# A fused attention and mixture-of-experts kernel on one core: the loads of the raw sums move between the two halves of the score stacks, and the second normalization, the routing and the scatter move four heads back

## The chip, the cores and the metric

The kernel runs on one core of a Trainium2 chip. A core has five engines that run their own instruction streams and meet only at semaphores: TensorE (PE, matrix products into the eight PSUM banks), VectorE (DVE), ScalarE (ACT), GpSimd (POOL) and SyncE (SP), which here only issues DMAs. The metric is the device time of one launch in microseconds. It was run three times: median 698.74 us, 696.1 to 700.15.

## The reference

`x` and `ctx` are 32 x 64 x 256 in float32. The layer norm of `x` attends to `ctx` (keys and values at once). The 64 channels are the contracted axis, 8 for each of 8 heads, so each of the 32 batches has eight 256 x 256 score matrices. Behind it come a second layer norm, a router (top 4 of 16 experts) and the experts.

```python
qh = q.reshape(B, h, dq, Lq); kh = k.reshape(B, h, dq, Lk); vh = v.reshape(B, h, dv, Lk)
qk = jnp.einsum('bhdq,bhdl->bhql', qh, kh) * scale
ret = jnp.einsum('bhql,bhdl->bhdq', _softmax(qk), vh).reshape(B, Dv, Lq)
...
logits = x @ router_weight.T + router_bias
top_val, top_idx = jax.lax.top_k(logits, TOP_K)          # 4 of 16, then softmax over the 4
gate_up = einsum('th,ehd->etd', x, gate_up_proj) + gate_up_proj_bias[:, None, :]
glu = gate * sigmoid(gate * 1.702)                       # gate <= 7, up in [-7, 7]
out = (einsum('etd,edh->eth', (up + 1.0) * glu, down_proj) + down_proj_bias) * router_scores
...
x = x + tanh(g_xattn) * gamma * attention(layernorm(x), ctx, ctx)
x = x + tanh(g_ffn) * moe(layernorm(x))
```

## The kernel before

The 2048 rows of `x` are 16 tiles of 128 rows; a tile is two batches with eight attention heads each, so 16 heads. The first part of the kernel (to about 390 us) is a software pipeline over steps t = -2 to 20. In a step every engine goes through 16 positions (`at` = 0 to 15), one for each head of tile t; below, "head 4" is position 4 of a step. All orders are written out by hand: an engine does what stands at a position in the order of the code, and stages of other tiles are hung on positions with a lag. `s.on(3)` or `s.tile(3)` is work on tile t - 3, `s.on(-2)` on tile t + 2. Every wait is on a semaphore, and a waiting instruction holds up all that stands behind it on its engine or queue.

The way of a tile u through the steps:

- Steps u - 2 and u - 1: first normalization (DVE: `bn_stats` L732, `bn_aggr` L736, variance L745; POOL: power -1/2 in `rstd`; DVE: `qf` L756), then queries and keys are split into three bfloat16 parts each (ACT L571 to L580, POOL L503 to L518). SP copies the parts in 12 DMAs (`stack_load`, L300, six for each side) into the stack of the tile, on which the score products run; a stack has four slots.
- Step u: for each head PE makes the scores (L897) and DVE their row maxima (L713). Two PSUM banks take turns, so the scores of head g wait for the maximum of head g - 2. The maxima are split by POOL (`mpart`, L476 and L477), transposed by PE (L948, head 2 of step u + 1) and copied into the stack.
- 27 heads behind the scores, PE makes the transposed scores (L890), ACT their exponential (L562), and five heads later PE the product with the values (L880, eight products at two of every four heads: 0, 1, 4, 5, 8, 9, 12, 13).
- Step u + 2, head 14: ACT copies the sums of the tile (numerators and denominators) out of PSUM (L611), and SP stores them in DRAM (`sums_out`, L316, the last thing of SP's step).
- Step u + 3: SP waits for that store and loads the sums in another layout (`sums_in`, L325 and L327); DVE takes the reciprocals of the denominators (L762); SP stores these (`reciprocals_out`, L333) and loads them again, broadcast over partitions (`reciprocals_in`, L342). POOL multiplies and adds to `x` (L527, L528), which gives `x1`.
- Step u + 4: second normalization (DVE `bn_stats` L719, `bn_aggr` L723, L741, POOL `rstd`, DVE `pay` L750), PE transposes (L958), ACT copies `hT` (L616), PE makes the router's logits (L967), DVE routes: sum with the bias, best values, their indices, a one-hot `hot`, counts `pick`, running counts `seen` (L656 to L676).
- Step u + 5: PE ranks (L929, L930), DVE row numbers `slots`, POOL scatters the rows to their experts in DRAM (L484, four indirect DMAs).

SP also loads in each step a tile of `ctx` and one expert's weights `wgu` (512 KB) and `wdn` (256 KB). The second part (from about 400 us) runs the experts over 79 chunks of rows and adds the results up; the change does not touch it.

Of the kernel before, what the change touches and what calls it, by code (L numbers as in the profile page):

```python
# [39 lines left out]
def flamingo_gated_kernel(nc, x, ctx_in, g_xattn, g_ffn, gamma, router_w, router_b,  # L40
# [31 lines left out]
    with ExitStack() as stack:  # L72
# [55 lines left out]
        rs1 = sb("rs1", [P, 2, 2], F32)  # L128
# [58 lines left out]
        S = {n: sem(n) for n in names}  # L187
# [93 lines left out]
        def _(sp):  # L281
# [62 lines left out]
            def body(s):  # L344
                t = 2 * s.half + s.odd

                if s.on(3):
                    sums_in(t - 3)
                if s.on(3):
                    reciprocals_out(t - 3)  # L350
                if s.on(-1):
                    if t == -1:
                        sp.wait_ge(S["stacks_set"], 2)
                    stack_load(t + 1, 0)
                if s.on(3):
# [70 lines left out]
        def _(pool):  # L426
# [60 lines left out]
            def body(s):  # L487
# [5 lines left out]
                if s.on(1):  # L493
                    max_parts(s.tile(1)[0])
                if s.on(4):
                    u, uh, r = s.tile(4)
                    rstd(rs2, u, r, S["var2"], S["rstd2"])
# [8 lines left out]
                if s.on(-2):  # L506
                    u, uh, r = s.tile(-2)
                    rstd(rs1, u, r, S["var1"], S["rstd1"])
# [35 lines left out]
        def _(act_e):  # L544
            def body(s):
# [7 lines left out]
                if True:  # L553
                    for at in range(PAIRS):
# [91 lines left out]
        def _(dve):  # L646
            nc.vector.memset(PV[:], 0.0)
            def route(s, at):
# [3 lines left out]
                if s.on(4):  # L652
                    done = 9 * u
                    if at == 10:
                        dve.wait_ge(S["logits"], u + 1)
                        nc.vector.tensor_tensor(lg[:], RB[:, 0:E], br[:], ALU.add).then_inc(S["route_link"], 1)  # L656
                    if at == 11:
                        dve.wait_ge(S["route_link"], done + 1)
                        nc.vector.max(best[:], lg[:]).then_inc(S["route_link"], 1)
                    if at == 12:  # L660
# [3 lines left out]
                    if at == 13:  # L664
# [3 lines left out]
                    if at == 14:  # L668
# [4 lines left out]
                    if at == 15:  # L673
# [3 lines left out]
                u, uh, r = s.tile(5)  # L677
                if s.on(5):
                    done = 9 * u + 7
                    if at == 0:  # L680
                        dve.wait_ge(S["route_link"], done)
                        nc.vector.tensor_scalar(pay[:, r, H:PW].bitcast(U32), dst[:], tok_f[:, bass.ds(u, 1)], None, ALU.add)
                    if at == 1:
                        dve.wait_ge(S["ranks"], u + 1)
                        nc.vector.tensor_tensor(slot_base[:], RB[:, E:2 * E], e_region, ALU.add).then_inc(S["route_link"], 1)
                    if at == 2:
                        dve.wait_ge(S["route_link"], done + 1)
                        nc.vector.tensor_tensor(tmp[:], hot[:], slot_base[:].unsqueeze(1).to_broadcast([P, TOPK, E]),
                                                ALU.mult).then_inc(S["route_link"], 1)
                    if at == 3:  # L690
                        dve.wait_ge(S["route_link"], done + 2)
# [3 lines left out]
            def body(s):  # L695
# [9 lines left out]
                for at in range(PAIRS):  # L705
# [10 lines left out]
                    if s.on(4) and at == 0:  # L716
# [3 lines left out]
                    if s.on(4) and at == 1:  # L720
# [3 lines left out]
                    if s.on(-2) and at == 5:  # L724
# [8 lines left out]
                    if s.on(-2) and at == 6:  # L733
# [4 lines left out]
                    if s.on(4) and at == 2:  # L738
# [3 lines left out]
                    if s.on(-2) and at == 7:  # L742
# [3 lines left out]
                    if s.on(4) and at == 4:  # L746
# [12 lines left out]
                    if s.on(3) and at == 4:  # L759
# [99 lines left out]
        def _(pe):  # L859
# [40 lines left out]
            def body(s):  # L900
                t = s.tile(0)[0]
                for at in range(PAIRS):
# [22 lines left out]
                    if at == 0 and s.on(5):  # L925
# [24 lines left out]
                    if at == 6 and s.on(4):  # L950
# [9 lines left out]
                    if at == 9 and s.on(4):  # L960
# [97 lines left out]
```

## Time and profile before

| | us |
|---|---|
| median of the three runs | 698.74 |
| profiled execution | 688.56 |
| its span, first to last instruction | 686.7 |
| steps 3 to 14 (store of tile 0's sums to that of tile 12's) | 60.94 to 316.65 |
| step 15 | 316.65 to 332.80 |
| TensorE busy, over the span | 531.9 (77%) |
| VectorE busy | 457.7 (67%) |
| ScalarE busy | 271.6 (40%) |
| GpSimd busy | 241.6 (35%) |

Busy times are shares of the whole span, over parts with different limits; what matters for a change in the steps is who waits for whom there. The profile also gives the clock that TensorE was granted, as a share of 2.4 GHz: it is 1.00 or 0.50 at any moment, and a mean over a stretch lies between.

### The profile page before, as it was taken

How to read it: one execution, taken by the hardware profiler on the slowest of the kernel's cores; microseconds unless marked ns; L12 is line 12 of the kernel's file. 1: busy time of each engine (PE TensorE's matmuls, PEld its weight loads, DVE VectorE, ACT ScalarE, POOL GpSimd, SP SyncE). 2: the span in 40 equal slices, each digit the busy share in tenths (PEclk: the TensorE clock that was granted, in tenths of full speed). 3: DMA queues.
4: the chain of work that ended last, by engine and by line, in shares of the span. 5: the costliest groups of instructions: out<-in, count | busy, mean ns of one | idle time of the engine just before them, and what ended most of it. 6: DMA issues, size and time to landing. Idle time of an engine off the chain costs nothing.

```text
span 686.7 us, 13237 instructions
## 1 busy us (share of the span) xinstructions
PE 531.9 (77%) x3188; PEld 240.7 (35%) x3189; DVE 457.7 (67%) x1275; ACT 271.6 (40%) x626; POOL 241.6 (35%) x331
## 2 busy tenths in 40 slices
PE   0677687777778787789885189999999999999700
PEld 0112122222222222222222136566665655666400
DVE  3767556666667666566423457887878777878668
ACT  2137445455455555455552023333333333333200
POOL 8222213455345443362433503323332323333300
PEclk9999657788566655665755589999999999999955
DMA  2686334454344453453534422232222222222089
GB/s 78 161 248 185 109 112 133 138 149 147 103 144 150 140 148 85 138 160 123 196 126 157 157 67 88 86 89 67 85 78 86 77 72 94 88 79 81 7 289 322
DMA packets 89244, 86.59 MB, mean 126 GB/s; under 512 B 15961, under 2 KB 79472, under 8 KB 89200
## 3 DMA queue, kind: packets, MB, share of 16 engines
q1 hardware_dynamic: 81248, 68.48, 33.8%
q0 software_dynamic: 6864, 17.32, 6.9%
q8 instruction: 21, 0.34, 0.2%
q10 hardware_dynamic: 1088, 0.26, 0.2%
q14 instruction: 23, 0.19, 0.1%
HBM read 46.94 MB, written 28.19 MB: 109 GB/s over the span
## 4 chain that ended last, share of the span: by engine, by line
PE 45%; DMA 19%; SPq 17%; DVE 10%; issue 5%; ACT 2%; POOL 2%; DVEq 0%; ACTq 0%; POOLq 0%
PE bank L999 18%; SPq L300 10%; PE bank L1018 9%; DMA att_raw<-area 9%; PE bank L880 6%; DMA work<-att_raw 5%; PE bank L890 5%; DVE xs L853 3%; DVE mx L713 3%; PE bank L1009 2%; PE bank L1028 2%; SPq L342 2%; SPq L327 1%; DMA yd<-work,idxc 1%; PE bank L967 1%
## 5 line engine op out<-in xcount | busy, mean ns | idle before, releaser
L713 DVE TENSOR_REDUCE mx<-bank 128x2 f32<-128x512 f32 x256 | 172.6, 682 | 65.0 <-PE bank L897 63.2
L562 ACT ACTIVATE work<-bank 128x512 f32<-128x512 f32 x256 | 151.7, 600 | 149.8 <-PE bank L890 144.3
L890 PE MATMUL bank<-area 64*128 64x256 bf16 x512 | 125.2, 352 | 65.1 <-DVE mx L713 42.6
L999 PE MATMUL bank<-wgu,work 128*128 x316 | 149.1, 594 | 2.4 <-ACT work L629 1.6
L537 POOL DMA_INDIRECT yd<-work,idxc x79 | 77.4, 979 | 180.3 <-DVE work L836 174.3
L897 PE MATMUL bank<-area 62*128 62x256 bf16 x512 | 128.7, 356 | 9.6 <-DMA area<-work 6.2
L880 PE MATMUL bank<-work 128*32 128x256 f32 x1024 | 118.4, 549 | 0.7 <-ACT work L562 0.7
L890 PEld LDWEIGHTS bank<-area 64*128 64x128 bf16 x512 | 35.3, 104 | 180.5 <-ACT work L562 103.1
L1018 PE MATMUL bank<-wdn,work 128*128 x316 | 83.1, 386 | 1.8 <-ACT work L641 1.6
L484 POOL DMA_INDIRECT xd<-pay,slots x64 | 64.7, 1011 | 19.0 <-issue 12.9
L826 DVE TENSOR_TENSOR work<-bank,area 128x512 f32<-128x512 f32 x79 | 54.7, 692 | 21.6 <-PE bank L999 15.0
L999 PEld LDWEIGHTS bank<-wgu,work 128*128 128x128 f32 x316 | 53.9, 190 | 42.9 <-issue 41.1
L629 ACT COPY work<-bank 128x256 f32<-128x256 f32 x79 | 29.4, 372 | 94.5 <-PE bank L1009 82.7
L635 ACT ACTIVATE work<-work 128x256 f32<-128x256 f32 x79 | 34.8, 440 | 70.4 <-DVE work L828 70.4
L1018 PEld LDWEIGHTS bank<-wdn,work 128*128 128x128 f32 x316 | 53.9, 190 | 9.5 <-issue 4.0
L897 PEld LDWEIGHTS bank<-area 62*128 62x128 bf16 x512 | 34.8, 106 | 23.5 <-DVE mx L713 13.8
L1009 PEld LDWEIGHTS bank<-ident,work 128*128 128x128 f32 x158 | 22.2, 141 | 42.6 <-issue 42.6
L467 POOL TENSOR_TENSOR rs<-rs,minus_half 128x1 f32<-128x1 f32 x32 | 18.1, 564 | 50.9 <-DVE rs L741 45.7
L880 PEld LDWEIGHTS bank<-work 128*32 128x32 f32 x1024 | 23.9, 129 | 34.1 <-issue 22.4
L762 DVE RECIPROCAL work<-work 128x32 f32<-128x32 f32 x16 | 5.6, 352 | 44.7 <-DMA work<-att_raw 44.7
L842 DVE SCALAR_TENSOR_TENSOR work<-work 128x256 f32<-128x256 f32 x79 | 33.5, 425 | 2.7
L503 POOL TENSOR_TENSOR area<-area,work 128x256 f32<-128x256 f32 x16 | 10.6, 663 | 69.8 <-ACT work L571 69.8
(135 smaller groups left out, 560.5 us busy)
## 6 DMA issues: line engine op xcount, KB each, us to landing
area<-work SPq DMA_DIRECT2D x192, 64.0 KB, 2.0
work<-xd SPq DMA_DIRECT2D x79, 136.0 KB, 2.1
wgu<-in_L_ffn_gate_up_proj SPq DMA_DIRECT2D x16, 512.0 KB, 4.1
area<-yd SPq DMA_DIRECT2D x16, 512.0 KB, 8.3
wdn<-in_L_ffn_down_proj SPq DMA_DIRECT2D x16, 256.0 KB, 4.5
att_raw<-area SPq DMA_DIRECT2D x16, 256.0 KB, 4.5
area<-_L_ffn_gate_up_proj_bias SPq DMA_DIRECT2D x8, 512.0 KB, 5.9
xd<-zpay SPq DMA_DIRECT2D x4, 544.0 KB, 5.8
```

The costliest lines, as they stand in the source:

```text
L300: sp.dma_start(stk[n::DH, slot, side], parts[:, u % 2, part]).then_inc(stk_in[slot], 16)
L484: nc.gpsimd.indirect_dma_start(out=xd, out_offset=IndexOnAxis(slots[:, r, k:k + 1], 0), in_=pay[:, r], in_offset=None).then_inc(sc_out[r], 16)
L537: nc.gpsimd.indirect_dma_start(out=yd, out_offset=IndexOnAxis(idxc[:, slot:slot + 1], 0), in_=ysb[:, slot], in_offset=None, bounds_check=T ...
L562: nc.scalar.activation(prob[:, n % HEADS], ST[n % 2][:], ACT.Exp, scale=SCALE).then_inc(S["exp_ready"], 1)
L713: nc.vector.tensor_reduce(mx[:, t % 2, to:to + 2], S1[at % 2][:].rearrange("p (c l) -> p c l", c=2), AX.X, ALU.max).then_inc(S["max_ready" ...
L826: link(nc.vector.tensor_tensor(gub[:, slot % 2].rearrange("p f two -> p (f two)"), GU[slot % 2][:], bias_gu[:, e], ALU.add))
L880: ins = nc.tensor.matmul(PV[32 * strip:32 * (strip + 1), b * L:(b + 1) * L], vt_flat[:, u % 2, c, at:at + 4 * DH], prob[:, n % HEADS, c * ...
L890: return nc.tensor.matmul(ST[n % 2][:, c * L:(c + 1) * L], stk[lo:lo + 64, u % 4, 1, h, c * P:(c + 1) * P], stk[lo:lo + 64, u % 4, 0, h], ...
L897: return nc.tensor.matmul(S1[g % 2][:, c * L:(c + 1) * L], stk[lo:lo + MROW, u % 4, 0, h, c * P:(c + 1) * P], stk[lo:lo + MROW, u % 4, 1, ...
L999: ins = nc.tensor.matmul(GU[slot % 2][:], xT[:, slot % 2, c * P:(c + 1) * P], wgu[:, e, c], start=(c == 0), stop=(c == HC - 1))
L1009: ins = nc.tensor.transpose(XTB[:, c * P:(c + 1) * P], xt[:, slot, c * P:(c + 1) * P], ident[:])
L1018: ins = nc.tensor.matmul(YB[slot % 2][:, 0:H], actT[:, slot % 2, c * P:(c + 1) * P], wdn[:, e, c], start=(c == 0), stop=(c == HC - 1))
```

## The change

In SP's step, `sums_in` moves from the front to a place between the two sides of the stacks, `reciprocals_out` from ahead of the stacks to behind them, and `reciprocals_in` from between the sides to behind the loads of context and weights. DVE's reciprocal moves from head 4 to 9. The second normalization, the routing, the ranks and the row numbers move four heads back on DVE and PE (logits three, from head 9 to 12), and the copy `hT` on ACT from head 7 to 11; DVE's routing now runs over into the next step, and POOL's scatter waits accordingly. The first normalization's statistics move from heads 5, 6, 7 to 2, 3, 5, and POOL takes its power -1/2 first.

```diff
             def body(s):
                 t = 2 * s.half + s.odd
-                if s.on(3):
-                    sums_in(t - 3)
-                if s.on(3):
-                    reciprocals_out(t - 3)
                 if s.on(-1):
...
                     stack_load(t + 1, 0)
                 if s.on(3):
-                    reciprocals_in(t - 3)
+                    sums_in(t - 3)
                 if s.on(-1):
                     stack_load(t + 1, 1)
+                if s.on(3):
+                    reciprocals_out(t - 3)
...
                     sp.dma_start(wdn[:, t], down[t].rearrange("(c p) f -> p c f", p=P)).then_inc(S["w_in"], 16)
+                if s.on(3):
+                    reciprocals_in(t - 3)
...
-                        if at == 7 and s.on(4):
+                        if at == 11 and s.on(4):
                             u = s.tile(4)[0]
                             act_e.wait_ge(S["h_T"], u + 1)
...
-                    if s.on(4) and at == 0:
+                    if s.on(4) and at == 4:
                         u, uh, r = s.tile(4)
                         dve.wait_ge(S["x1_ready"], u + 1)
...
-                    if s.on(-2) and at == 5:
+                    if s.on(-2) and at == 2:
...
-                    if s.on(3) and at == 4:
+                    if s.on(3) and at == 9:
                         u, uh, r = s.tile(3)
                         dve.wait_ge(nd_in[r], 48 * (uh + 1))
...
-                    if at == 0 and s.on(5):
+                    if at == 4 and s.on(5):
                         u, uh, r = s.tile(5)
                         pe.wait_ge(S["route1"], u + 1)
...
-                    if at == 6 and s.on(4):
+                    if at == 10 and s.on(4):
...
-                    if at == 9 and s.on(4):
+                    if at == 12 and s.on(4):
                         u = s.tile(4)[0]
                         pe.wait_ge(S["h_T_copied"], u + 1)
```

What SyncE issues in a step in the middle of the run, from one store of raw sums to the next; before:

```order
L316 DMA att_raw<-area 128x2x256
L325 DMA work<-att_raw 128x1x32
L327 DMA work<-att_raw 64x1x256 x2
L333 DMA rden_dram<-work 128x32
L300 DMA area<-work 16x8x256 x6
L342 DMA work<-rden_dram 64x1x256 x2
L300 DMA area<-work 16x8x256 x6
L366 DMA area<-in_ctx 128x256
L369 DMA wgu<-in_L_ffn_gate_up_proj 128x2x512
L370 DMA wdn<-in_L_ffn_down_proj 128x2x256
L316 DMA att_raw<-area 128x2x256
```

and in the change (lines 364 to 368 are the old 366 to 370):

```order
L316 DMA att_raw<-area 128x2x256
L300 DMA area<-work 16x8x256 x6
L325 DMA work<-att_raw 128x1x32
L327 DMA work<-att_raw 64x1x256 x2
L300 DMA area<-work 16x8x256 x6
L333 DMA rden_dram<-work 128x32
L364 DMA area<-in_ctx 128x256
L367 DMA wgu<-in_L_ffn_gate_up_proj 128x2x512
L368 DMA wdn<-in_L_ffn_down_proj 128x2x256
L342 DMA work<-rden_dram 64x1x256 x2
L316 DMA att_raw<-area 128x2x256
```

The six DMAs of side 0 now stand ahead of the loads of the sums (L325, L327), and the store and load of the reciprocals (L333, L342) behind side 1.

What VectorE does from the counts `pick` on, ahead of TensorE's ranks; before, this is heads 14, 15 and 0:

```order
L713 TENSOR_REDUCE mx<-bank 128x2
L671 TENSOR_REDUCE pick<-hot 128x16
L672 TENSOR_TENSOR tmp<-hot,iota_f 128x64
L713 TENSOR_REDUCE mx<-bank 128x2
L675 TENSOR_TENSOR seen<-seen,pick 128x16
L676 TENSOR_REDUCE dst<-tmp 128x16
L713 TENSOR_REDUCE mx<-bank 128x2
```

and in the change heads 2, 3 and 4:

```order
L713 TENSOR_REDUCE mx<-bank 128x2
L732 BN_STATS st<-xs 128x6
L674 TENSOR_REDUCE pick<-hot 128x16
L675 TENSOR_TENSOR tmp<-hot,iota_f 128x64
L713 TENSOR_REDUCE mx<-bank 128x2
L736 BN_AGGR mv<-st 128x2
L678 TENSOR_TENSOR seen<-seen,pick 128x16
L679 TENSOR_REDUCE dst<-tmp 128x16
L713 TENSOR_REDUCE mx<-bank 128x2
```

Two instructions of the first normalization have come in ahead of `seen`, for which the ranks wait.

What ScalarE does from head 7 to head 13 of a step, where L571, L574, L577 and L580 are the casts of the split; before:

```order
L571 CAST work<-area 128x256
L616 COPY hT<-bank 128x256
L562 ACTIVATE work<-bank 128x512 x3
L574 CAST work<-area 128x256
L562 ACTIVATE work<-bank 128x512
L577 CAST work<-area 128x256
L562 ACTIVATE work<-bank 128x512 x2
L580 CAST work<-area 128x256
```

and in the change:

```order
L571 CAST work<-area 128x256
L562 ACTIVATE work<-bank 128x512 x3
L574 CAST work<-area 128x256
L562 ACTIVATE work<-bank 128x512
L577 CAST work<-area 128x256
L616 COPY hT<-bank 128x256
L562 ACTIVATE work<-bank 128x512 x2
L580 CAST work<-area 128x256
```

The copy `hT` has moved from head 7 to behind the cast of head 11.

## Rows read from the trace of the kernel before

**Rows 1.** Busy us by stretch (instructions): PE, PEld, DVE, ACT, POOL; PE's clock, DMA share, GB/s

```profile
105.83:126.45 20.62, 13.67 (x135) 4.68 (x135) 13.66 (x41) 11.47 (x24) 9.17 (x13) 0.83 0.45 135
230.29:252.16 21.87, 18.15 (x141) 5.80 (x142) 13.52 (x37) 11.15 (x24) 9.40 (x14) 0.60 0.45 132
252.16:274.73 22.57, 18.25 (x141) 5.81 (x139) 14.12 (x40) 11.47 (x25) 9.71 (x14) 0.58 0.43 126
316.65:332.80 16.15, 14.51 (x141) 4.76 (x137) 12.98 (x36) 10.21 (x21) 6.42 (x9) 0.79 0.56 179
...
60.94:316.65 255.71, 197.43 (x1662) 64.62 (x1658) 162.52 (x441) 135.08 (x284) 104.73 (x154) 0.68 0.45 133
```

**Rows 2.** Timeline of SP from 209 us: start, us, line, what, count

```profile
209.99 0.37 SPq L316 DMA_DIRECT2D att_raw<-area  x1
214.23 0.56 SPq L325 DMA_DIRECT2D work<-att_raw  x1
214.84 1.28 SPq L327 DMA_DIRECT2D work<-att_raw  x2
...
218.76 3.81 SPq L300 DMA_DIRECT2D area<-work  x6
...
224.06 4.56 SPq L300 DMA_DIRECT2D area<-work  x6
```

**Rows 3.** Waits of SP, 60.94 to 316.65: total us, times, longest

```profile
SPq L325 <- DMA att_raw<-area: 53.0, 12, 5.2
```

**Rows 4.** Waits of PE, the same stretch

```profile
PE bank L890 <- DVE mx L713: 39.7, 46, 4.8
PE bank L890 <- DMA area<-work: 14.9, 8, 4.1
```

**Rows 5.** Timeline of PE: in brackets the idle time before, and its releaser

```profile
209.76 0.37 PE L890 MATMUL bank<-area 64*128 64x256 bf16 x1 [0.48 <-DVE mx L713]
...
210.65 0.19 PE L929 MATMUL bank<-pick,before 128*128 128x16 bf16 x1 [0.28 <-DVE seen L675]
...
230.21 0.27 PE L890 MATMUL bank<-area 64*128 64x256 bf16 x1 [1.77 <-DMA area<-work]
...
233.85 0.31 PE L948 MATMUL bank<-identb,mpart 128*64 128x128 bf16 x1
```

**Rows 6.** Waits of DVE, 60.94 to 316.65

```profile
DVE work L762 <- DMA work<-att_raw: 27.5, 12, 4.8
DVE st L719 <- POOL xs L528: 10.7, 7, 1.7
```

**Rows 7.** Timeline of DVE from 217 us

```profile
217.94 0.35 DVE L762 RECIPROCAL work<-work 128x32 f32<-128x32 f32 x1 [0.82 <-DMA work<-att_raw]
...
218.75 0.41 DVE L732 BATCH_NORM_STATS2 st<-xs 128x6 f32<-128x256 f32 x1
219.08 0.68 DVE L713 TENSOR_REDUCE mx<-bank 128x2 f32<-128x512 f32 x1
219.67 0.17 DVE L736 BATCH_NORM_AGGREGATE mv<-st 128x2 f32<-128x6 f32 x1
```

**Rows 8.** Timeline of ACT from 220 us

```profile
220.18 0.38 ACT L616 COPY hT<-bank 128x256 f32<-128x256 f32 x1
...
224.53 0.60 ACT L562 ACTIVATE work<-bank 128x512 f32<-128x512 f32 x1
225.02 0.41 ACT L577 CAST work<-area 128x256 bf16<-128x256 f32 x1
```

**Rows 9.** Chain that ended last, behind the last store: start, us, what

```profile
369.18 3.39 DMA att_raw<-area
...
378.81 2.59 DMA work<-rden_dram
```

**Rows 10.** Timeline of POOL at 211 us

```profile
211.47 0.73 POOL L527 TENSOR_TENSOR work<-work 128x256 f32<-128x256 f32 x1
```

**Rows 11.** The page's DMA issues: line, count, KB each, median us to landing

```profile
wdn<-in_L_ffn_down_proj SPq DMA_DIRECT2D x16, 256.0 KB, 4.5
```

More of the change, by code:

```diff
@@ L494, in body @@
                     max_parts(s.tile(1)[0])
+                if s.on(-2):
+                    u, uh, r = s.tile(-2)
+                    rstd(rs1, u, r, S["var1"], S["rstd1"])
                 if s.on(4):
@@ L505, in body @@
                     scatter_rows(s, (1,))
-                if s.on(-2):
-                    u, uh, r = s.tile(-2)
-                    rstd(rs1, u, r, S["var1"], S["rstd1"])
                 if s.on(-2):
@@ L653, in route @@
                     done = 9 * u
-                    if at == 10:
+                    if at == 14:
                         dve.wait_ge(S["logits"], u + 1)
                         nc.vector.tensor_tensor(lg[:], RB[:, 0:E], br[:], ALU.add).then_inc(S["route_link"], 1)
-                    if at == 11:
+                    if at == 15:
                         dve.wait_ge(S["route_link"], done + 1)
                         nc.vector.max(best[:], lg[:]).then_inc(S["route_link"], 1)
-                    if at == 12:
+                u, uh, r = s.tile(5)
+                if s.on(5):
+                    done = 9 * u
+                    if at == 0:
                         dve.wait_ge(S["route_link"], done + 2)
@@ L663, in route @@
                         nc.vector.max_index(tidx[:], best[:], lg[:]).then_inc(S["route_link"], 1)
-                    if at == 13:
+                    if at == 1:
                         dve.wait_ge(S["route_link"], done + 3)
@@ L667, in route @@
                                                 ALU.is_equal).then_inc(S["route_link"], 1)
-                    if at == 14:
+                    if at == 2:
                         dve.wait_ge(S["route_link"], done + 4)
@@ L672, in route @@
                         nc.vector.tensor_tensor(tmp[:], hot[:], k_base, ALU.mult).then_inc(S["route_link"], 1)
-                    if at == 15:
+                    if at == 3:
                         dve.wait_ge(S["route_link"], done + 6)
@@ L676, in route @@
                         nc.vector.tensor_reduce(dst[:], tmp[:].rearrange("p k e -> p e k"), AX.X, ALU.add).then_inc(S["route_link"], 1)
[L677 to L681, printed above, removed]
+                    if at == 4:
+                        dve.wait_ge(S["route_link"], done + 7)
                         nc.vector.tensor_scalar(pay[:, r, H:PW].bitcast(U32), dst[:], tok_f[:, bass.ds(u, 1)], None, ALU.add)
-                    if at == 1:
+                    if at == 5:
                         dve.wait_ge(S["ranks"], u + 1)
                         nc.vector.tensor_tensor(slot_base[:], RB[:, E:2 * E], e_region, ALU.add).then_inc(S["route_link"], 1)
-                    if at == 2:
-                        dve.wait_ge(S["route_link"], done + 1)
+                    if at == 6:
+                        dve.wait_ge(S["route_link"], done + 8)
                         nc.vector.tensor_tensor(tmp[:], hot[:], slot_base[:].unsqueeze(1).to_broadcast([P, TOPK, E]),
                                                 ALU.mult).then_inc(S["route_link"], 1)
-                    if at == 3:
-                        dve.wait_ge(S["route_link"], done + 2)
+                    if at == 7:
+                        dve.wait_ge(S["route_link"], done + 9)
                         with nc.allow_low_precision("whole numbers under 2 ** 24"):
@@ L719, in body @@
                         nc.vector.bn_stats(st2[:], xs[:, u]).then_inc(S["stats2_link"], 1)
-                    if s.on(4) and at == 1:
+                    if s.on(4) and at == 5:
                         u, uh, r = s.tile(4)
@@ L732, in body @@
                         nc.vector.bn_stats(st1[:], xs[:, u]).then_inc(S["stats1_link"], 1)
-                    if s.on(-2) and at == 6:
+                    if s.on(-2) and at == 3:
                         u, uh, r = s.tile(-2)
@@ L736, in body @@
                         nc.vector.bn_aggr(mv1[:, r], st1[:]).then_inc(S["stats1"], 1)
-                    if s.on(4) and at == 2:
+                    if s.on(4) and at == 6:
                         u, uh, r = s.tile(4)
@@ L741, in body @@
                         nc.vector.tensor_scalar(rs2[:, r, 0:1], mv2[:, r, 1:2], EPS, None, ALU.add).then_inc(S["var2"], 1)
-                    if s.on(-2) and at == 7:
+                    if s.on(-2) and at == 5:
                         u, uh, r = s.tile(-2)
@@ L745, in body @@
                         nc.vector.tensor_scalar(rs1[:, r, 0:1], mv1[:, r, 1:2], EPS, None, ALU.add).then_inc(S["var1"], 1)
-                    if s.on(4) and at == 4:
+                    if s.on(4) and at == 8:
                         u, uh, r = s.tile(4)
```

## The prediction, written before the changed kernel was run

> **What bounds the kernel now.** I read the windows by step first, then the timeline and the waits of the queue SyncE, then the waits and timelines of TensorE and VectorE in the same stretch. The stretch that the change touches is steps 3 to 14: from the store of tile 0's raw sums at 60.94 us to that of tile 12 at 316.65, 255.71 us or 21.3 us a step. TensorE is busy for 197.43 us of it and idle for 58.3 [rows 1]. The reader is to see two things there. The same work costs TensorE 13.67 us in a step at a mean granted clock of 0.83 and 18.25 at 0.58: the clock, at 1.2 or 2.4 GHz by turns, matters as much as any wait. And step 15, which loads no stack and splits no tile, takes 16.15 us with only 1.6 us of TensorE idle: this is what a step without the long waits looks like.
>
> SyncE is the engine without slack. After the store at 209.99 it waits 4.2 us for that store, issues three loads to 216.1, can go on when the reciprocal ends at 218.3, issues side 0, the reciprocals and side 1 until 228.6, then context and weights, and stores again at 230.29 [rows 1, 2, 7]: 20.3 us, with two waits in series ahead of the stacks. Over the twelve steps the first of them costs it 53.0 us [rows 3]. Side 1 lands last, and TensorE waits for stacks 14.9 us in all. Its other wait, 39.7 us in 46 pieces, is for the row maxima [rows 4]. A usual piece is 0.48 us [rows 5]; behind the long ones stands VectorE, which is stopped for 27.5 us at the reciprocal by sums that have not landed, once in each of 12 steps [rows 6]. If the other 34 pieces are usual ones (34 x 0.48 = 16.3), the 12 long ones hold 23.4 us. The usual ones make 1.4 us a step, close to the 1.6 idle of step 15.
>
> **The change, part by part.** No instruction is added or taken away; places change.
>
> *SyncE.* Counted from the store of the sums: side 0 is issued by 0.4 + 3.8 = 4.2 us; the wait for the store (longest 5.2 [rows 3]) ends by 5.6; three loads take 1.9, to 7.5; side 1 takes 3.8 to 4.6, to 12.1; landing takes some 1.6 more (issue ended at 228.6, TensorE went on at 230.21 [rows 2, 5]), 13.7. TensorE wants the stack 17 heads after the store, 17.2 us even in a step of 16.15. So the 14.9 us go, with 3.5 us to spare. The raw sums land 3.7 us after the first of their loads is issued (214.23 to 217.94 [rows 2, 7]), at 9.3; VectorE now asks for them 10 heads after the store, behind a maximum and `qf`: 10.1 + 1.0 us in a step of 16.15. So the 23.4 us go too. Removed: 38.3 us. VectorE's wait at `x1` (10.7 us [rows 6]) I count at nothing: it lies under TensorE's transposes and value products of heads 0 and 1; where the full clock takes that cover away, up to 10.7 us more would go. The wait at `qf` that POOL's earlier power shortens lies under value products in the same way.
>
> *Ranks, TensorE head 0 to head 4.* They wait for `seen`. At head 0 TensorE idles 0.48 us for the maximum and 0.28 for `seen`, 0.76 together [rows 5]. At head 4 VectorE has the first normalization's statistics in between as well: 0.33 (from the start of L732 to the next maximum) and up to 0.17 for L736 [rows 7]; against this TensorE has the transpose of the maxima to do, 0.31 [rows 5]. So it idles 0.76 + 0.5 - 0.31 = 0.95 there, where the old head 4 had the usual 0.48 less that transpose, 0.2; head 0 keeps 0.48 and loses 0.28. Net 0.75 - 0.28, some 0.45 us a step; I take 0.4, since at the full clock the pieces are shorter. Bounds: 0 (hidden) and 1.2 (no cover).
>
> *Logits, head 9 to head 12.* They wait for ScalarE's copy `hT`, which now stands at head 11 behind that head's exponential and the cast L577: 0.49 + 0.41 + 0.38 = 1.28 us after the exponential began [rows 8]. TensorE has head 12's scores to do meanwhile, some 0.45, and then waits 0.8 us. Before, two heads lay in between. Bounds 0.4 and 1.0.
>
> *VectorE crowding.* Logit sum, best, index and one-hot leave heads 10 to 13 for 14, 15, 0 and 1, so heads 0 to 9 hold everything else, the second normalization's statistics (0.4 and 0.2, as L732 and L736) with them. At half clock TensorE's work hides this; at the full clock VectorE paces those heads. I charge 0.4 us a step; bounds 0 and 1.1.
>
> *Reciprocals behind the weights.* SyncE issues the broadcast load of the reciprocals after `wgu` and `wdn`. Alone it lands 2.6 us after issue [rows 9]; a store behind weights takes 4.2 us [rows 2] against 3.4 without them [rows 9], 0.8 more. POOL takes the data up 1.5 us after the next store (211.47 [rows 10] against 209.99), so a step and 1.5 us after its own: 21.4 us in a step of 19.9. The reciprocal is done at 10/16 x 19.9 + 1.4 = 13.8; its store and the loads of context and weights take 2.0, the two loads 1.3, and the second lands by 16.4 + 2.6 + 0.8 = 19.8. It is hidden by 1.6 us. The Trainium skill (DMA: Bandwidth & Descriptors, Queues, rings and completion order) speaks against this place: each DMA engine takes descriptors in ring order, and the increment of a semaphore lands only after every earlier write of that engine. The trace agrees as far as the store behind the weights goes, 0.8 us later; by the rule at its hardest, which is rival 2, the sum would be 16.7 - 13 = 4 us.
>
> *Steps 15 to 17* keep the late logits, 3 x 0.8 = 2.4 us lost; the chain behind the last store has its old order.
>
> Sum: 38.3 - 12 x (0.4 + 0.8 + 0.4) - 2.4 = 38.3 - 19.2 - 2.4 = 16.7 us gained. TensorE's busy time I leave at 197.43 / 12 = 16.45 us a step: whether the clock goes up or down is a rival. A step then takes 21.3 - (38.3 - 19.2)/12 = 19.7 us. The sum is made against the profiled execution, 688.56 us (a span of 686.7), which would become 671.9; that one ran 10.2 us under the median of the runs shown, 698.74. From the median: **682 us**.
>
> **The rivals.**
> 1. *The clock rises.* In step 15, without long waits, it was 0.79 and TensorE busy 14.51 us [rows 1]. Were all twelve steps like that, another 12 x 1.94 = 23 us would go: 659. Against it: two new waits a step, at heads 4 and 12.
> 2. *The reciprocals land late.* If the load cannot land before the weights have (4.5 us after `wdn`'s issue [rows 11]) and then needs its own 2.6, it comes at 15.4 + 7.1 = 22.5, 1.1 us after POOL wants it. POOL's parts of the maxima come behind it, and TensorE's transpose at head 2 behind those: 12 x 1.1 = 13 us, 695. For it only that the store behind weights is 0.8 us late; against it that it is no later. The Trainium skill's rule of ring order (same page and section) would give this.
> 3. *The clock falls* (the other side). A step at 0.58 had TensorE busy 18.25 us: 12 x 1.8 = 21.6 us lost, 703.6, slower by 0.7%. The place is the idle at head 4: if the granted clock falls there in each step and the wait at head 12 keeps it down, busy time grows; from about 17.8 us a step (16.45 + 16.7/12) the gain is gone. For it: the step that begins with a wait of 1.77 us at 230.21 [rows 5] shows 0.60 [rows 1]. Against it: the waits removed are longer than those added.
> 4. *It does nothing.* Side 1 still stands behind the wait for the store. If the stacks came late all the same, 699; the 3.5 us to spare speak against it.
>
> **How the numbers follow.** The forecast has 0.50, and its own range from the bounds of the three added costs: all at their worst would be 3.3 us a step and leave nothing, but the crowding is paid at the full clock and the other two weigh at the half, so I take at most 2.3 (35.9 - 27.6 = 8 us gained) and at least 0.4 (31 us): 668 to 691. Rival 1 has 0.20, rival 2 0.12, rival 3 0.13, rival 4 0.05. A measurement of this kernel can tell about 0.5% (3.5 us) from no change. Faster is the forecast and rival 1, 0.70; no change rivals 2 and 4, 0.17; slower rival 3, 0.13. The range goes from just below rival 1, 655, to just under rival 3, 703; it leaves out about half of rival 3 and the tail of rival 1.
>
> **What would show it.** Right: SyncE's wait at the store under 1.5 us, and side 0 issued ahead of it; no TensorE wait for stacks; no VectorE wait at the reciprocal; TensorE waiting for `seen` about 0.5 to 1 us at head 4 and for `hT` about 0.8 at head 12; steps of 19 to 20.5 us with PE busy near 16.5. Wrong: PE busy far from 16.5, at another clock (rivals 1, 3); POOL waiting at L527 in most steps (rival 2); stack waits still there (rival 4).

## The result, and the profile after

The changed kernel ran at a median of 654.80 us (four runs, 651.3 to 656.69) against 697.42 for the kernel before (four runs, 687.55 to 700.15): the medians are 42.6 us apart, where 16.7 were forecast. The ratio 0.9459 (95% interval 0.9338 to 0.958, 5.4% faster) leaves out the two slow runs of the kernel before, 698.74 and 700.15, and stands for 37.4 us. The measured time lies just under the low end of the range (655), 4 us from rival 1 (659).

The profiled execution took 654.37 us (span 652.5, mean clock 0.86). Against the one before (688.56) the 34.2 us less are 38.4 less in steps 3 to 14, 0.9 in step 15 and 2.1 in steps 16 and 17, with 0.7 more ahead of them and 6.5 more behind the last store. There the change adds nothing that shows: 324.1 us behind it here, and as many in e4 below, which has none of the change (317.5 in the trace of before). The windows of the changed kernel answer to [rows 1]: steps 3 to 14 as a whole, the step behind the store at 168.25, the longest one, step 15, and steps 16 and 17 (columns as there).

```profile
61.62:278.92 217.30, 168.13 (x1662) 57.94 (x1658) 165.75 (x434) 134.90 (x284) 103.22 (x152) 0.82 0.54 159
...
168.25:186.14 17.89, 13.04 (x143) 4.70 (x139) 14.22 (x40) 11.38 (x25) 9.66 (x15) 0.90 0.51 152
...
223.51:244.80 21.29, 16.97 (x143) 5.82 (x139) 14.68 (x40) 11.47 (x25) 10.42 (x15) 0.63 0.48 141
...
278.92:294.18 15.26, 11.96 (x141) 4.43 (x137) 13.00 (x36) 10.29 (x21) 6.45 (x9) 1.00 0.40 126
294.18:328.45 34.27, 27.83 (x201) 8.96 (x201) 9.76 (x49) 17.85 (x34) 14.01 (x18) 0.64 0.54 163
```

A step takes 18.1 us instead of 21.3. Of the 38.4 us only 9.1 come out of TensorE's idle time (58.3 to 49.2); 29.3 come out of its busy time (197.43 to 168.13 for the same 1662 products), at a mean clock of 0.82 instead of 0.68. I had left the busy time as it was.

SyncE has become an engine with slack. Before, beside the wait of [rows 3], it had to wait for ScalarE's copy of the sums at the end of only 5 of the 12 steps:

```profile
SPq L316 <- ACT area L611: 4.6, 5, 1.7
```

Its waits in the same stretch of the changed kernel:

```profile
SPq L316 <- ACT area L611: 26.2, 12, 4.6
SPq L333 <- DVE work L762: 21.2, 11, 2.8
SPq L325 <- DMA att_raw<-area: 0.8, 2, 0.7
SPq L342 <- DMA rden_dram<-work: 0.5, 1, 0.5
```

The 53.0 us for the store are 0.8 now. Instead it waits 26.2 us at the end of its step until ScalarE has copied the sums: it is early, not late. One step of its timeline, as in [rows 2], shows the order at work:

```profile
186.14 0.37 SPq L316 DMA_DIRECT2D att_raw<-area  x1
186.61 4.93 SPq L300 DMA_DIRECT2D area<-work  x6
191.64 0.56 SPq L325 DMA_DIRECT2D work<-att_raw  x1
...
193.61 3.80 SPq L300 DMA_DIRECT2D area<-work  x6
199.57 0.34 SPq L333 DMA_DIRECT2D rden_dram<-work  x1
...
201.54 1.31 SPq L342 DMA_DIRECT2D work<-rden_dram  x2
205.70 0.37 SPq L316 DMA_DIRECT2D att_raw<-area  x1
```

Side 1 is issued by 11.3 us after the store (12.1 were worked out); the reciprocals' store waits from 197.4 to 199.57 for VectorE, and behind the last issue at 202.85 the queue stands idle for 2.9 us. TensorE's waits, against [rows 4]:

```profile
PE bank L890 <- DVE mx L713: 16.4, 32, 1.4
PE bank L948 <- POOL mpart L477: 15.6, 8, 3.6
PE bank L929 <- DVE seen L678: 7.4, 10, 0.9
PE bank L890 <- ACT work L562: 4.9, 5, 1.1
PE bank L967 <- ACT hT L616: 4.9, 10, 0.9
```

The stacks (14.9 us) are gone, the waits for the maximum have fallen from 39.7 to 16.4, and none is longer than 1.4. Those for `seen` and `hT` are there as forecast. One that was not is second in size: the split maxima from POOL at head 2, 15.6 us in 8 steps. In the trace of before, `seen` and the split maxima stood at

```profile
PE bank L929 <- DVE seen L675: 1.2, 4, 0.5
PE bank L948 <- POOL mpart L477: 0.9, 2, 0.5
```

VectorE's waits, against [rows 6], show the reciprocal free of the sums and no line for `x1`:

```profile
DVE mx L713 <- PE bank L897: 50.1, 73, 3.2
DVE work L762 <- DMA work<-att_raw: 0.6, 1, 0.6
```

### The profile page after: what moved, and what is told of

It is laid out like the page before. It is cut to its first block, busy times and chain, and to the rows that moved or that the text cites. A ratio compares the mean times of both kernels' runs of the same rounds, so it can differ in the third digit from the quotient of the medians.

```text
span 652.5 us, 13237 instructions
## 1 busy us (share of the span) xinstructions
PE 500.5 (77%) x3188; PEld 235.1 (36%) x3189; DVE 462.4 (71%) x1275; ACT 271.6 (42%) x626; POOL 241.8 (37%) x331
## 4 chain that ended last, share of the span: by engine, by line
PE 56%; DVE 13%; DMA 8%; SPq 7%; issue 6%; POOL 6%; ACT 3%; DVEq 0%; ACTq 0%; POOLq 0%
PE bank L999 21%; PE bank L1018 10%; PE bank L880 9%; PE bank L890 7%; DVE mx L713 5%; SPq L300 4%; DVE xs L853 4%; DMA work<-rden_dram 3%; PE bank L1009 3%; PE bank L1028 2%; POOL xd L484 2%; DMA att_raw<-area 2%; PE bank L967 1%; POOL work L527 1%; POOL xs L528 1%
## 5 line engine op out<-in xcount | busy, mean ns | idle before, releaser
L562 ACT ACTIVATE work<-bank 128x512 f32<-128x512 f32 x256 | 149.8, 600 | 106.9 <-PE bank L890 103.4
L999 PE MATMUL bank<-wgu,work 128*128 x316 | 152.7, 606 | 2.7 <-ACT work L629 2.0
L890 PE MATMUL bank<-area 64*128 64x256 bf16 x512 | 110.6, 318 | 29.6 <-DVE mx L713 19.0
L897 PE MATMUL bank<-area 62*128 62x256 bf16 x512 | 115.7, 326 | 9.6 <-DMA area<-work 6.2
L880 PE MATMUL bank<-work 128*32 128x256 f32 x1024 | 102.8, 482 | 0.1
L890 PEld LDWEIGHTS bank<-area 64*128 64x128 bf16 x512 | 33.7, 100 | 127.0 <-ACT work L562 90.2
L826 DVE TENSOR_TENSOR work<-bank,area 128x512 f32<-128x512 f32 x79 | 54.7, 692 | 25.4 <-PE bank L999 18.1
L484 POOL DMA_INDIRECT xd<-pay,slots x64 | 64.7, 1011 | 19.1 <-issue 12.8
L897 PEld LDWEIGHTS bank<-area 62*128 62x128 bf16 x512 | 33.3, 102 | 22.7 <-DVE mx L713 13.8
L839 DVE TENSOR_TENSOR work<-work 128x256 f32<-128x256 f32 x79 | 33.6, 425 | 2.4 <-ACT work L635 1.5
L836 DVE TENSOR_TENSOR work<-bank,area 128x256 f32<-128x256 f32 x79 | 33.0, 418 | 2.4 <-PE bank L1018 2.4
L880 PEld LDWEIGHTS bank<-work 128*32 128x32 f32 x1024 | 22.4, 120 | 28.5 <-issue 23.8
```

The source lines that it names most:

```text
L484: nc.gpsimd.indirect_dma_start(out=xd, out_offset=IndexOnAxis(slots[:, r, k:k + 1], 0), in_=pay[:, r], in_offset=None).then_inc(sc_out[r], 16)
L562: nc.scalar.activation(prob[:, n % HEADS], ST[n % 2][:], ACT.Exp, scale=SCALE).then_inc(S["exp_ready"], 1)
L826: link(nc.vector.tensor_tensor(gub[:, slot % 2].rearrange("p f two -> p (f two)"), GU[slot % 2][:], bias_gu[:, e], ALU.add))
L880: ins = nc.tensor.matmul(PV[32 * strip:32 * (strip + 1), b * L:(b + 1) * L], vt_flat[:, u % 2, c, at:at + 4 * DH], prob[:, n % HEADS, c * ...
L890: return nc.tensor.matmul(ST[n % 2][:, c * L:(c + 1) * L], stk[lo:lo + 64, u % 4, 1, h, c * P:(c + 1) * P], stk[lo:lo + 64, u % 4, 0, h], ...
L897: return nc.tensor.matmul(S1[g % 2][:, c * L:(c + 1) * L], stk[lo:lo + MROW, u % 4, 0, h, c * P:(c + 1) * P], stk[lo:lo + MROW, u % 4, 1, ...
```

## The experiments

Two theories stood against each other. The clock theory: the new order lets TensorE run more of the time at 2.4 GHz, and that is the gain. The queue theory: before, SyncE's loop of issues and waits set the length of a step whatever the clock, and the gain is that this loop no longer does. The first four kernels tell them apart, and say which part of the change pays; the others take the waits that are left one by one. Each median stands against runs of the kernel before that were timed beside it (695.27 for e1 to e4, 695.03 for e5 to e8, 693.94 for e9 to e12). The last four columns are of steps 3 to 14 in the profiled execution: their length, TensorE's busy time and idle time in them, and its mean granted clock. That execution is the fastest of its runs in e2, e3, e7 and e9 and the slowest in e6, e10 and e11, so small differences of steps between kernels say little.

| | median us | ratio to before | steps | busy | idle | clock |
|---|---|---|---|---|---|---|
| before | 697.42 | 1 | 255.71 | 197.43 | 58.3 | 0.68 |
| the change | 654.80 | 0.9459 [0.9338, 0.958] | 217.30 | 168.13 | 49.2 | 0.82 |
| e1_sync_only | 673.74 | no interval | 241.81 | 189.45 | 52.4 | 0.72 |
| e2_sync_recip | 648.12 | 0.9384 [0.9274, 0.9495] | 210.12 | 162.15 | 48.0 | 0.85 |
| e3_old_sync | 729.82 | 1.0559 [1.046, 1.0659] | 290.85 | 183.74 | 107.1 | 0.72 |
| e4_filler | 690.51 | 0.9961 [0.9915, 1.0008] | 256.28 | 191.60 | 64.7 | 0.82 |
| e5_recip_early | 652.31 | 0.9409 [0.9315, 0.9503] | 220.48 | 173.78 | 46.7 | 0.79 |
| e6_x1_behind | 640.36 | 0.9205 [0.9132, 0.9279] | 212.54 | 170.40 | 42.1 | 0.82 |
| e7_logits13 | 644.35 | 0.9295 [0.9218, 0.9371] | 211.24 | 164.45 | 46.8 | 0.82 |
| e8_logits11 | 662.50 | 0.9513 [0.9411, 0.9616] | 223.38 | 177.65 | 45.7 | 0.77 |
| e9_ranks5 | 644.14 | 0.9286 [0.9243, 0.9329] | 207.04 | 163.75 | 43.3 | 0.84 |
| e10_after_filler | 650.16 | 0.9366 [0.9319, 0.9414] | 218.54 | 174.44 | 44.1 | 0.85 |
| e11_two | 621.58 | 0.8970 [0.8912, 0.9028] | 193.07 | 152.79 | 40.3 | 0.90 |
| e12_three | 619.17 | 0.8917 [0.8874, 0.8961] | 185.22 | 146.48 | 38.7 | 0.95 |

**e1: SyncE's order alone.** The kernel before with the new order of the queue and nothing else.

```diff
-                if s.on(3):
-                    sums_in(t - 3)
-                if s.on(3):
-                    reciprocals_out(t - 3)
...
-                    reciprocals_in(t - 3)
+                    sums_in(t - 3)
...
+                if s.on(3):
+                    reciprocals_out(t - 3)
...
+                if s.on(3):
+                    reciprocals_in(t - 3)
```

> The kernel before with only SyncE's new order; VectorE's reciprocal stays at head 4, the second normalization at head 0. Theory A (the gain is mostly TensorE's clock, which the long waits kept down): the stack waits go, but the sums land about 9 us after their store while VectorE asks for them after 5 to 6 heads, so VectorE stops some 2 to 4 us a step at the reciprocal; clock stays near 0.7, time 685 to 700. Theory B (the gain is SyncE's queue alone, its two round trips ahead of the stacks): most of the gain is already here, 655 to 670.

One run took 659.19 us and three 673.41 to 675.39, so no interval can be given; the profile is of one of the three. The median lies between the ranges of the two theories, the one run in that of theory B. VectorE's wait at the reciprocal:

```profile
DVE work L762 <- DMA work<-att_raw: 25.4, 12, 5.6
```

The stack waits are gone, but the reciprocal still stands at head 4 and stops VectorE in each of 12 steps, as in [rows 6]. SyncE is now free (62.5 us of waiting for ScalarE's copy). This wait is not all that sets the step, though. Two neighbouring steps, at clocks of 0.61 and 0.90 (columns as in [rows 1]):

```profile
203.23:224.98 21.75, 17.84 (x143) 5.69 (x139) 13.95 (x40) 11.28 (x25) 9.54 (x15) 0.61 0.44 132
224.98:242.55 17.57, 13.27 (x143) 4.61 (x139) 13.34 (x40) 11.62 (x25) 9.25 (x15) 0.90 0.56 163
```

TensorE is idle for 3.9 and 4.3 us in them; the 4.2 us between their lengths are busy time. With the queue out of the way the length of a step follows TensorE's clock. The order of the queue by itself gives a part of the gain, 21.5 us by the median and 36 by the single run; which of them is typical stays open.

**e2: SyncE's order and the reciprocal at head 9.** e1 and one number more.

```diff
-                    if s.on(3) and at == 4:
+                    if s.on(3) and at == 9:
                         u, uh, r = s.tile(3)
```

> The kernel before with SyncE's new order and the reciprocal at head 9; second normalization, ranks, routing, first statistics stay where they were. Theory A: no stack wait and no wait at the reciprocal, VectorE still waits for x1 at head 0, 1 to 3 us a step as steps get shorter; clock up to 0.75 to 0.85, 660 to 675, so the shift of the second normalization is worth the smaller part. Theory B: as e1, 655 to 670.

648.12 us, 47 less than before, and less than either theory had: as fast as the whole change, whose interval overlaps (the two were not timed side by side, and the four runs of e2 lie 2.1% apart, 638.37 to 652.2). The second normalization, the routing and the scatter stand where they stood. TensorE's waits:

```profile
PE bank L890 <- DVE mx L713: 18.9, 38, 2.5
PE bank L890 <- ACT work L562: 16.3, 14, 1.9
PE bank L948 <- POOL mpart L477: 8.5, 7, 1.4
PE bank L929 <- DVE seen L675: 4.0, 10, 0.5
```

So the shift of four heads adds nothing that can be measured here. It does what it says, since VectorE waits 26.1 us for `x1` in e2 and not at all in the change; but it brings waits of its own in exchange.

**e3: the change with SyncE's old order.** The diff is e1's, taken back in the changed kernel.

> The changed kernel with SyncE's old order; the reciprocal at head 9 then stands ahead of both sides of the stacks. Both theories: side 0 goes out 4 to 5 heads later than before, stacks late by some 4 us in each step, 720 to 760; TensorE waits 4 us or more a step for stacks. Theory A: clock falls to 0.6 or lower.

729.82 us, 5.6% slower than before. SyncE's waits:

```profile
SPq L333 <- DVE work L762: 70.6, 12, 7.8
SPq L325 <- DMA att_raw<-area: 50.8, 12, 5.4
```

and TensorE's longest sum:

```profile
PE bank L890 <- DMA area<-work: 70.8, 11, 8.9
```

In the old order all twelve stack DMAs stand behind the store of the reciprocals. With the reciprocal at head 9 the queue waits for it up to 7.8 us, and TensorE up to 8.9 for the stacks. Without the new order of the queue the late reciprocal, with the rest of the change around it, costs 35 us; with it, it makes the difference between e1 and e2. The order pays by itself, the late reciprocal only behind it. Both theories had this time; theory A's clock of 0.6 or lower did not come, it is 0.72.

**e4: filler in the kernel before.** Twelve more products in a step at heads 6 and 15.

```diff
+        FILL = {6: 6, 15: 6}
...
+                    if after and s.on(0) and at in FILL:
+                        for _ in range(FILL[at]):
+                            nc.tensor.matmul(MVB[:, L:2 * L], ones[:], ones[:].unsqueeze(1).to_broadcast([P, 2, P]), start=True, stop=True)
```

> The kernel before with twelve extra matmuls a step (six of 128x256 behind head 6 and six behind head 15, into unused columns of a PSUM bank; their results are not used), placed just ahead of TensorE's two long waits. No wait is removed and work is added, 1.3 us a step at the full clock, 2.6 at half. Theory A (the clock): TensorE's clock rises by 0.05 or more, busy time of the real work falls, and the time is under that of the kernel before, 675 to 692. Theory B (waits alone): the same waits, 697 to 715.

The windows view of its steps, and of two single steps:

```profile
60.90:317.18 256.28, 191.60 (x1803) 73.81 (x1802) 162.36 (x443) 136.06 (x284) 105.44 (x156) 0.82 0.45 133
...
148.04:169.55 21.51, 13.28 (x153) 5.67 (x155) 13.89 (x42) 11.79 (x25) 11.52 (x17) 1.00 0.48 140
277.00:298.67 21.67, 18.16 (x153) 6.68 (x152) 13.29 (x37) 10.79 (x24) 7.81 (x12) 0.68 0.46 131
```

and SyncE's wait for the store (L326 is the old L325):

```profile
SPq L326 <- DMA att_raw<-area: 53.0, 12, 5.5
```

The clock rises from 0.68 to 0.82, the value that the change has, and TensorE's busy time falls by 5.8 us although it does 141 products more. The steps take 256.28 us, as before (255.71): the idle time has grown by 6.4. The 53.0 us for the store are the 53.0 of before. And within this one kernel a step at the full clock is as long as one at 0.68, with 4.9 us less of busy time in it. While SyncE's loop (its issues, the two round trips and VectorE's reciprocal) sets the step, the clock buys nothing. The median, 690.51, lies in the range of theory A and under that of B, but its interval includes no change at all; it is the steps that decide, and for the queue theory, as far as the start of the gain goes.

**e5: the reciprocals ahead of context and weights.** In the changed kernel, `reciprocals_in` directly behind `reciprocals_out`.

```diff
                     reciprocals_out(t - 3)
+                if s.on(3):
+                    reciprocals_in(t - 3)
...
-                if s.on(3):
-                    reciprocals_in(t - 3)
```

> The changed kernel with the broadcast load of the reciprocals put back ahead of the loads of context and weights. In its profile POOL waited at L527 for this load 5.8 us in the twelve steps, one 4.3 us piece of it. Theory 1 (hidden, as in the sum): no change, 651 to 659. Theory 2 (rival 2, the reciprocals behind the weights hold POOL and through it the maxima's parts up, 15.6 us of TensorE wait): 640 to 648, and the wait at L948 under 5 us. Against a gain: SyncE now waits for the reciprocals' store ahead of the loads.

652.31 us, as theory 1 had it: no difference from the change that the intervals show. POOL waits 9.9 us at L527 here, and in the change

```profile
POOL work L527 <- DMA work<-rden_dram: 5.8, 2, 4.3
```

TensorE still waits 11.4 us at L948. No cost of the place behind the weights shows; rival 2 is out.

**e6: POOL's products behind the split maxima.** In the changed kernel, `x1` of a tile (L527, L528) goes from the end of POOL's step to behind `max_parts` of the next.

```diff
                     max_parts(s.tile(1)[0])
+                if s.on(4):
+
+                    u, uh, r = s.tile(4)
...
-                if s.on(3):
-
-                    u, uh, r = s.tile(3)
```

The timeline of POOL in the changed kernel shows what it is about:

```profile
185.93 0.99 POOL L484 DMA_INDIRECT xd<-pay,slots  x1 [0.15 <-issue]
187.23 0.96 POOL L484 DMA_INDIRECT xd<-pay,slots  x1 [0.30 <-issue]
188.21 0.73 POOL L527 TENSOR_TENSOR work<-work 128x256 f32<-128x256 f32 x1
189.03 0.72 POOL L528 TENSOR_TENSOR xs<-xs,work 128x256 f32<-128x256 f32 x1
189.69 0.21 POOL L476 CAST mpart<-mx 128x32 bf16<-128x32 f32 x1
189.99 0.24 POOL L477 TENSOR_TENSOR mpart<-mx,mpart 128x32 bf16<-128x32 f32 x1
```

and that of TensorE who waits:

```profile
190.28 0.24 PE L948 MATMUL bank<-identb,mpart 128*64 128x128 bf16 x1 [1.82 <-POOL mpart L477]
...
191.81 0.20 PE L929 MATMUL bank<-pick,before 128*128 128x16 bf16 x1 [0.74 <-DVE seen L678]
```

Ahead of the two small operations on the maxima, POOL has two scatters and the two products of `x1` to do; TensorE, at head 2 since 188.46, waits until 190.28.

> The changed kernel with POOL's two products that make x1 moved behind the next step's parts of the maxima, so that TensorE's transpose of the maxima does not wait for them. Theory 1 (the order on POOL is what makes TensorE wait 15.6 us for the parts): that wait falls under 3 us and the time to 640 to 648. Theory 2 (POOL is late in any case, behind the split and the scatter): the wait stays above 8 us, 651 to 659. VectorE asks for x1 at head 4, so it should not wait for it.

640.36 us, below e5, which was timed beside it, and the wait has shrunk:

```profile
PE bank L929 <- DVE seen L678: 10.5, 10, 1.3
...
PE bank L948 <- POOL mpart L477: 1.3, 4, 0.3
```

That this order made the 15.6 us wait is shown. About half of the 14.3 us comes back at other waits: at `seen` (7.4 to 10.5), for the maximum (16.4 to 19.0) and for the exponentials (4.9 to 6.0).

**e7 and e8: the logits at head 13 and at head 11** instead of 12.

```diff
-                    if at == 12 and s.on(4):
+                    if at == 13 and s.on(4):
```

> The changed kernel with the logits one head later, at 13. TensorE waited 4.9 us for ScalarE's copy hT in the twelve steps. Theory 1 (a wait costs its own length): the wait goes, 648 to 652. Theory 2 (a wait also pulls TensorE's clock down): 640 to 648, with the mean clock of the steps above 0.85. Theory 3 (VectorE paces there): 652 to 657.

> The changed kernel with the logits one head earlier, at 11, so that the one wait for hT is longer by a head's scores, some 0.5 to 1 us a step. Theory 1 (its own length): 6 to 12 us more, 661 to 667. Theory 2 (the clock as well): 667 to 680 with the clock of the steps under 0.78. Theory 3 (hidden, since VectorE paces): under 660.

644.35 and 662.50 us, the one below every run of e5, the other not told apart from it. TensorE's largest wait in e7:

```profile
PE bank L948 <- POOL mpart L477: 19.2, 11, 2.6
```

and two of those in e8:

```profile
PE bank L967 <- ACT hT L616: 14.9, 11, 1.7
...
PE bank L948 <- POOL mpart L477: 6.5, 4, 3.7
```

A head further back the wait for `hT` is gone, a head further forward it is 14.9 us. The idle time hardly differs between the two (46.8 and 45.7), because what TensorE doesn't wait for `hT` it waits for the split maxima. The 12.1 us between their steps are all in the busy time (164.45 and 177.65), at 0.82 and 0.77 of the full clock. The changed kernel shows the same from step to step (windows above): 17.89 us at 0.90 and 21.29 at 0.63, with 4.85 and 4.32 us of idle time. Here, where SyncE no longer sets the step, the clock does pay; the clock theory, wrong for the kernel before, holds this far for the one after. The ranges set down for e7 and e8 do not decide it: e7 has theory 2's time without its clock, e8 theory 2's clock with theory 1's time.

**e9: the ranks at head 5** instead of 4, with the three operations of the row numbers that follow one head later.

```diff
-                    if at == 4 and s.on(5):
+                    if at == 5 and s.on(5):
```

> The changed kernel with TensorE's ranks at head 5 instead of 4, and the three routing instructions behind them one head later too. TensorE waited 7.4 us for seen in the twelve steps. Theory 1 (a wait costs its own length): that wait goes, 645 to 650. Theory 3 (the wait only takes the place of one for the maxima, since VectorE is what is late at heads 2 to 4): the wait for maxima grows by as much, 651 to 658.

644.14 us, with an interval just below that of the change (0.9329 against 0.9338). TensorE has no wait for `seen` any more, its waits for the maximum have not grown (14.8 us), so theory 3 is out, and the steps take 207.04 us.

**e10: filler in the changed kernel,** eight more products in a step at heads 2 and 12.

```diff
+        FILL = {2: 4, 12: 4}
```

> The changed kernel with eight extra matmuls a step (four of 128x256 at head 2 ahead of the transpose of the maxima, four at head 12 ahead of the logits; results not used), where TensorE waits for POOL and for ScalarE. No wait is removed; 0.9 us of work a step is added at the full clock, mostly under these waits. Theory A (with SyncE out of the way the clock is what bounds): clock of the steps up from 0.82 to 0.88 or more, 640 to 650. Theory B (the waits bound it, the clock follows): 653 to 665 whatever the clock.

650.16 us, not told apart from the change and in neither theory's range; the clock is 0.85 instead of 0.82, TensorE does 96 products more, and the steps take 218.54 us instead of 217.30. What the filler costs and what its clock gives can't be told apart in this run; together they are nothing.

**e11 and e12: the places put together,** e6 and e7, and then e9 as well; the diffs are theirs.

> The changed kernel with x1 behind the parts of the maxima on POOL (e6) and the logits at head 13 (e7). If waits cost their own length and the two gains, 14 and 10 us against the changed kernel, add up: 628 to 634. If what is left is paced by VectorE: 634 to 641.

> The same with the ranks at head 5 as in e9. If each of the three waits costs its own length: 622 to 630. If VectorE's work in heads 0 to 9 paces those heads: no better than e11, 630 to 641.

621.58 and 619.17 us, both below every range set down for them. The two gains together are 33 us where 25 would be their sum (14.4 and 10.5), and the clock of the steps is 0.90 and 0.95: with these waits gone more than their own length went. e12 is the fastest version by its median, 10.8% under before; its interval overlaps that of e11. Its steps in the windows view:

```profile
59.82:245.04 185.22, 146.48 (x1662) 53.80 (x1658) 158.55 (x434) 134.40 (x284) 103.07 (x152) 0.95 0.62 186
```

and TensorE's waits in them:

```profile
PE bank L890 <- DVE mx L713: 29.2, 48, 3.0
PE bank L890 <- ACT work L562: 8.1, 17, 0.7
```

A step is 15.4 us at 0.95 of the full clock. VectorE is busy for 158.55 of 185.22 us, more than TensorE, and most of TensorE's idle time is for the row maxima: VectorE looks like what is next, which no run has tried.

## Why the prediction was right, and where it was short

**Right.** The two waits that were to go went, at the places named: the stacks from 14.9 us to none, the reciprocal from 27.5 to 0.6. The waits for the maximum were to fall to the usual pieces, 16.3 us; they are 16.4. In all 38.2 us of these waits went where 38.3 were to go. e1, e2 and e3 show that the whole gain needs both the queue's order and head 9. The reciprocals behind the weights are hidden (POOL waits at L527 in 2 of 12 steps), and e5 shows that the other place gives nothing. By the Trainium skill's rule (DMA: Bandwidth & Descriptors, Queues, rings and completion order) that descriptors are taken in ring order, rival 2 had the load come 1.1 us late in every step; the rows show no such wait in ten of the twelve.

**Sizes of the added waits.** For `seen` I had 0.4 us a step net, 4.8 in all: the wait went from 1.2 to 7.4, 6.2 more. For `hT` 0.8 a step, 9.6 in all: 4.9. The crowding of VectorE, 4.8, does not show as a wait for the maximum; TensorE's wait for the exponentials grew by 3.7 us. Steps 15 to 17 were to lose 2.4 us and took 3.0 less.

**The step that failed** is the sentence "TensorE's busy time I leave at 197.43 / 12 = 16.45 us a step: whether the clock goes up or down is a rival". It fell to 14.0, and these 29.3 us are the greater part of the gain. I took a step to be busy time plus waits, and the waits as what can be taken away. Before, SyncE's loop set the sum, and the two shared it out: the step from 105.83 has TensorE busy for 13.67 us, those from 230.29 and 252.16 for 18.15 and 18.25, and these are longer by 1.25 and 1.95 us only [rows 1]. e4 makes the same point by force. Once the loop was shortened, time fell out of both. The case was rival 1, which took 14.51 us a step from step 15 and reached 659; its busy time was good to 0.5 us a step, and its chance of 0.20 too small. That 659 comes so near is partly luck: taken from the profiled execution, rival 1 would give 648.6 where 654.37 was measured, with 10 us too little idle time in the steps and 6 us too much busy time. What I held against it, the two new waits a step, was no obstacle: they are 0.74 and 0.49 us where they occur.

**The term that was missing** stands against the gain. POOL was past its products before TensorE came to head 2 at the old pace (0.9 us of waiting); at the new one it isn't, and 15.6 us are lost. Rival 2 names the path, POOL's parts of the maxima behind its products and TensorE's head 2 behind those, but only for reciprocals that land late; that POOL's own work would be late in a shorter step has no term in the sum. With this term the idle time is 49.2 us where the forecast had 58.3 - 19.1 = 39.2. The two mistakes have opposite signs, and the first is the larger.

**What stays open.** Why the clock is 0.82 in one order and 0.77 in the next is not settled. Idle time as a sum doesn't order the runs: e3 idles for 107.1 us at 0.72, the kernel before for 58.3 at 0.68, e7 and e8 have nearly the same idle time at different clocks. Why the clock rose at all once the queue was out of the way is not shown either, only that the step then follows it. Nor was it tried whether e2, with no shift or a smaller one than four heads, does as well as e12 once the orders of e6, e7 and e9 are fitted to it.

## What to carry to other kernels

Where one queue's loop of issues and round trips is as long as the step, the busy time of the engine beside it is not a constant: it fills the step at whichever clock it gets, so compare steps at different clocks first, and if their lengths agree, the engine is not what bounds them. Follow each engine, at the new pace, past the instruction that was moved to the one behind it, because a step that gets shorter makes someone else late. A move that shows no gain by itself may still be worth keeping with its neighbours set right: the four heads gave nothing against e2, and the kernel with them and three small changes of place runs in 619 us. That the four heads are needed for this is not shown.

## What was not expected of the hardware

VectorE's one-hot `hot` took 0.215 us in each step of the kernel before. In the changed kernel it falls at the time of POOL's products of `x1`. Its instances in steps 3 to 14 as a group (behind the count the duration, min/median/max in ns):

```profile
L669 DVE TENSOR_TENSOR hot<-iota_f,tidx x10: 215/465/1160, 95.8 to 265.6; 128x64 f32<-128x64 f32 x10
```

and one of the longest in VectorE's timeline:

```profile
187.88 1.16 DVE L669 TENSOR_TENSOR hot<-iota_f,tidx 128x64 f32<-128x64 f32 x1
```

It begins 0.33 us ahead of POOL's L527 (188.21 to 188.94) and ends at 189.04, just behind it; another of 1.16 us, at 225.25, stands in the same way to the L527 at 225.58. Not all do: three that begin 0.32 to 0.35 us ahead of L527 take 0.51 or 0.52 and end while it runs. The one beside a scatter alone (L484, at 112.43) takes 0.21 us, and the maximum beside L528 (at 188.96), which reads a PSUM bank, keeps its 0.68. In e6, with the products elsewhere, `hot` takes 0.215 at the median and 0.30 at most. There the next operation of the same kind falls beside them, and now that one takes longer (its median is 0.216 in the change):

```profile
L675 DVE TENSOR_TENSOR tmp<-hot,iota_f x10: 210/360/675, 94.8 to 261.5; 128x64 f32<-128x64 f32 x10
```

The Trainium skill (GPSIMD Engine Reference, Specifications) says that GpSimd's SBUF interfaces are shared with VectorE, in contention with instructions that have two SBUF inputs; `hot` and `tmp` are such instructions, and these rows agree. In the steps it adds up to some 3.5 us of VectorE and decides nothing here.
